# Where the split maxima and the tile transposes stand in the order of a transformer layer

### Which function is being tuned?

```python
def attn(x):
    xh = x.reshape(b, t, H, HD).transpose(0, 2, 1, 3)
    q_c = (xh @ W_DQ.T) @ W_UQ.T
    q_c_norm = rms_norm(q_c, q_norm_w)
    q = concat([q_c_norm, q_c_norm @ W_QR.T])
    kv = (xh @ W_DKV.T) @ W_UKV.T
    k_c, v_c = kv[..., :HD], kv[..., HD:]
    k = concat([rms_norm(k_c, k_norm_w), xh @ W_KR.T])
    scores = q @ k.T * HD ** -0.5 + causal
    return (softmax(scores) @ v_c) @ W_O.T
def ffn(x):
    return gelu(x @ w1 + b1) @ w2 + b2
x = x + attn(layernorm(x))
x = x + ffn(layernorm(x))
```

### What does the change do?

Where a window has one key chunk (qb = 0), the pair's maxima are split directly behind the reduction at the end of the pair's fourth slot, and SyncE issues their transpose in that slot; with more chunks both stay in the first slot of the next pair. The tile transposes of the first norm (x_transpose) are issued one slot later, in all windows: in slots 4, 8, 12 and 16 of the window. Those of the second norm (rows_transpose) are issued one slot sooner unless the window has one chunk: in slots 13, 15, 17 and 19.

```diff
+def maxima_at(g):
+
+    m, qt = divmod(g, 4)
+    if 0 <= m < NP and qt == 3 and qb_of(m) == 0:
+        yield m
+    if 1 <= m <= NP and qt == 0 and qb_of(m - 1) > 0:
+        yield m - 1
...
-                if 1 <= n <= NP and qt == 0:
-                    m = n - 1
+                for m in maxima_at(gs):
                     sy.wait_ge(dv_lo, m + 1)
...
-                for nt in tile_at(gs, 3):
+                for nt in tile_at(gs, 4):
...
-                for wf, tc in ffn_tile_at(gs, 5):
+                for wf, tc in ffn_tile_at(gs, 5 if w % NB == 0 else 4):
                     rows_transpose(wf, tc)
...
-                    if qt == 0 and k == 0 and n >= 1:
+                    if qt == 0 and k == 0 and n >= 1 and qb_of(n - 1) > 0:
                         split_max(n - 1)
...
                         row_max(a // 4)
+                        if qb_of(a // 4) == 0:
+
+                            split_max(a // 4)
```

### What does the profiler show before the change?

One profiled execution on the slowest core, in us unless ns is written; L12 is line 12 of the kernel. 1 busy time (PEld: TensorE's weight loads), 2 busy tenths in 40 slices (PEclk: granted clock), 3 DMA queues, 4 the chain that ended last, 5 costly groups with the idle time before them and its releaser, 6 DMA issues.

```text
span 4459.1 us, 85634 instructions; the slowest of 8 cores (4434.2 to 4459.1 us)
## 1 busy us (share of the span) xinstructions
PE 3790.0 (85%) x30679; PEld 1941.8 (44%) x30679; DVE 1945.9 (44%) x2470; ACT 2012.5 (45%) x2954; POOL 1115.7 (25%) x742
## 2 busy tenths in 40 slices
PE   3467898999789988889878989889978899989988
PEld 2223444444345443444435454444444545444446
DVE  4342535634334463653324364563432446355410
ACT  3343445454334445455443545545434354545431
POOL 5332222211333231121124232221232323102000
PEclk6579999999899999999989999999989999999999
DMA  5579976554577775466467666665566766645344
GB/s 126 115 152 210 188 179 166 147 160 125 160 185 190 193 155 168 125 144 169 115 179 193 191 173 165 151 157 157 130 162 181 181 185 167 173 116 139 130 124 151
DMA packets 700703, 710.87 MB, mean 159 GB/s; under 512 B 495780, under 2 KB 609988, under 8 KB 667528
## 3 DMA queue, kind: packets, MB, share of 16 engines
q1 hardware_dynamic: 609240, 504.50, 44.7%
q0 software_dynamic: 53952, 115.36, 10.8%
q10 hardware_dynamic: 37104, 85.52, 7.3%
HBM read 503.92 MB, written 117.44 MB: 139 GB/s over the span
## 4 chain that ended last, share of the span: by engine, by line
PE 63%; DVE 9%; DMA 8%; ACT 7%; issue 7%; SPq 3%; POOL 1%; ACTq 1%; DVEq 0%; POOLq 0%
PE ps_f L1022 15%; PE ps_t L995 10%; PE ps_f L995 10%; PE ps_s L863 7%; PE ps_t L890 6%; DVE mcol L1183 6%; PE ps_pv L924 4%; PE ps_t L894 4%; ACT p_t L1300 4%; PE ps_l L929 3%; DMA mrow<-mst 2%; DMA x2T<-x2h 1%; DMA xl<-x2s 1%; PE ps_s L951 1%; DMA wst<-W 1%
## 5 line engine op out<-in xcount | busy, mean ns | idle before, releaser
L1183 DVE TENSOR_REDUCE mcol<-ps_s 128x2 f32<-128x1024 f32 (+3 forms) x1280 | 1362.2, 1064 | 1160.9 <-PE ps_s L863 689.3
L1300 ACT ACTIVATE p_t<-ps_t 128x1024 bf16<-128x1024 f32 (+3 forms) x1280 | 1147.1, 896 | 1566.4 <-PE ps_t L894 829.2
L1022 PE MATMUL ps_f<-wst,hT 128*128 128x256 bf16 x8192 | 1039.2, 277 | 0.0
L1022 PEld LDWEIGHTS ps_f<-wst,hT 128*128 128x128 bf16 x8192 | 759.1, 99 | 282.8 <-issue 164.6
L863 PE MATMUL ps_s<-k_sb,qT 64*128 64x512 bf16 (+3 forms) x2560 | 472.6, 361 | 245.7 <-DVE mcol L1183 212.7
L890 PE MATMUL ps_t<-mrow,aux_w 64*128 64x512 bf16 (+3 forms) x2560 | 472.3, 357 | 200.5 <-DMA mrow<-mst 106.1
L995 PE MATMUL ps_f<-x2T,wst 128*128 128x512 bf16 x2048 | 482.7, 390 | 69.2 <-DMA x2T<-x2h 57.1
L1218 DVE TENSOR_REDUCE ms<-sq 128x16 f32<-128x1024 bf16 x120 | 146.4, 1220 | 870.8 <-ACT vtok L1318 870.8
L894 PE MATMUL ps_t<-qT,k_sb 64*128 64x512 bf16 (+3 forms) x2560 | 475.6, 356 | 0.2 <-issue 0.2
L995 PE MATMUL ps_t<-x2T,wst 128*128 128x512 bf16 x2048 | 463.8, 379 | 13.0 <-ACT hT L1411 13.0
L924 PE MATMUL ps_pv<-p_t,v_sb 128*64 128x512 bf16 (+3 forms) x2560 | 469.0, 368 | 0.3 <-ACT p_t L1300 0.3
(11 more groups left out here) (146 smaller groups left out, 2897.3 us busy)
## 6 DMA issues: line engine op xcount, KB each, us to landing
wst<-w_s SPq DMA_DIRECT2D x240, 1024.0 KB, 6.6
xp<-x POOLq DMA_DIRECT2D x128, 256.0 KB, 5.6
x2s<-xp POOLq DMA_DIRECT2D x128, 256.0 KB, 3.4
xr<-x2s SPq DMA_DIRECT2D x64, 512.0 KB, 8.9
y<-xr SPq DMA_DIRECT2D x64, 512.0 KB, 5.2
xl<-x2s SPq DMA_DIRECT2D x62, 512.0 KB, 5.9
xln<-x POOLq DMA_DIRECT2D x60, 512.0 KB, 6.6
v_s<-vtok SPq DMA_DIRECT2D x64, 256.0 KB, 2.8
```

The costliest lines, as they stand in the source:

```text
L1022: i = t.matmul(ps_f[:, tc * 256:(tc + 1) * 256], hT[:, kc * 512 + tc * 128:kc * 512 + (tc + 1) * 128], wst[c % RING][:, kc % 16 * 256:(kc ...
L1183: v.tensor_reduce(out=mcol[n % 2][:].rearrange("p (s c) -> p s c", c=4)[:, 2 * qt:2 * qt + 2, k], in_=ps_s[:].rearrange("p (h c) -> p h c" ...
L1300: a.activation(out=p_t[tb_n % 4][:].rearrange("p (h q) -> p h q", q=512)[:, :, q0:512], in_=ps_t[:].rearrange("p (h q) -> p h q", q=512)[: ...
```

### How fast was the old version?

| | before |
|---|---|
| time, median of 3 runs | 4672.88 us (4671.19 to 4802.15) |
| time of the profiled execution | 4461.01 us |
| its span, slowest core | 4459.1 us (cores 4434.2 to 4459.1) |
| mean granted TensorE clock of the cores | 0.948 to 0.952 of full speed |
| TensorE (PE) matmul busy | 3790.0 us, 85% |
| VectorE (DVE) busy | 1945.9 us, 44% |
| ScalarE (ACT) busy | 2012.5 us, 45% |
| GpSimd (POOL) busy | 1115.7 us, 25% |
| chain that ended last | PE 63%, DVE 9%, DMA 8%, ACT 7%, issue 7%, SPq 3% |

### Did it help?

Run time went down by 1.1%.

| | before | after |
|---|---|---|
| time, median of 7 runs | 4671.19 us (4447.81 to 4802.15) | 4619.69 us (4403.93 to 4817.22) |
| undisturbed runs | 4447.81, 4454.36, 4459.18 us | 4403.93, 4407.59, 4412.0 us |
| ratio of the undisturbed runs | | 0.9886, 95% interval 0.9855 to 0.9917 |
| profiled execution, its time | 4461.01 us | 4407.59 us |
| mean granted clock of the cores | 0.948 to 0.952 | 0.953 to 0.956 |

The kernel is 1.14% faster, some 51 us of the undisturbed 4454.

A forecast was written before the change was run, and what follows sets the result against it. TensorE was taken to bound the kernel, busy 3790 of 4459 us. Maxima (48 to 64 us) and x2T (25 to 30) made 75 to 95 us, less a third about 60: 4613 us, between 4550 and 4675.

The forecast's parts named there:

- 25 to 30 us for x2T: In the twelve stretches with more chunks, second-norm transposes a slot sooner cut 25 to 30 of the first layer's 57.1 us wait.
- 48 to 64 us for the maxima: In the four one-chunk stretches, 3 to 4 us saved at each of 16 waits for the transposed maxima, 106.1 us in all.
- the deduction of a third: Taken off 75 to 95 us for row, weight and key-tile loads close behind and the context's transpose queuing behind the maxima's.
- the split goes out 0.7 us sooner: In one-chunk stretches the split follows the reduction at once, so the maxima's transpose should leave some 0.7 us sooner.
- the tile behind it in the queue: In one-chunk stretches the tile transpose comes behind the maxima's instead of ahead; an undisturbed landing saves about 3 us more.
- the very place from which the prediction took its numbers: Stretch from 1110 to 1300 us: reduction begins at 1140.08, maxima's transpose issued at 1141.61, TensorE goes on at 1147.45.
- the way to a slower kernel: Sooner transposes find x2h unfinished, holding the in-order transfer queue some 2 us at 48 tiles: about 4740 us; slower, chance 0.04.

### Why the prediction held, and where its reasons failed

**Predicted: about 60 us less, 4613 us.** Measured: 4619.69 us, ratio 0.9886, about 51 us. The sum was near, but its two terms were the wrong way round, and that their errors cancelled was luck. (75 to 95 us less a third is 50 to 63, so the 60 stood at the upper end of its own sum.)

**The main cause of the gain is that the second norm's tiles are transposed a slot sooner in the windows with several chunks.** With that alone, the kernel took 0.990 of the time before (interval 0.988 to 0.992), about 45 us; with everything else of the change but that, 0.9976 (0.9955 to 0.9997), about 11 us.

**Predicted: 25 to 30 us for x2T, of which a third would be lost.** This is the mis-sized term: it was put at 17 to 20 us net, where the part alone brought about 45. TensorE's wait for x2T fell by 32.6 us in the mean of the cores. Some of that was lost, as predicted: the burst's first matmul also waits until VectorE has taken the second layer's result out of its bank, and that wait rose by 7.2 us, so TensorE's standstill ahead of the 16 bursts fell by 25.4 us, from 58.1 to 32.7. But more came with it. The bursts, each some 62 us in which TensorE works for 58, became 5.5 us shorter in all: behind the standstill of 4.17 us in window 5, the first 16 matmuls took 6.39 us, where they took 3.61 at full clock, also behind the shorter wait of 1.71. Another 10.4 us were gained in the stretches between the bursts. With only the last of the four tiles sooner, the wait for x2T fell as far and the ratio was 0.9937: this tile ends the wait. The other three bring about 16 us by the difference of the ratios, 6.6 in the profiled executions. A place for it is a pile-up gone from SyncE's queue in two stretches behind windows 5 and 9 (8.3 us); the rest stays open.

**Predicted: 48 to 64 us for the maxima, of which a third would be lost.** What the wait would lose was seen rightly: the wait for the transposed maxima fell from 98.8 to 36.0 us in the mean, 62.8 us. But the deduction of a third was the step that failed: most of it was lost, since with x2T's transposes left in their old slot the rest of the change brought about 11 us (1 to 20 by the interval). It went mainly to the wait for the score maxima's columns, which VectorE writes (mcol). TensorE's waits on core 5 in the last 79 us ahead of window 4's burst, before (us in total, times, longest us):

```profile
PE ps_t L890 <- DMA mrow<-mst: 12.6, 3, 5.0
PE ps_f L995 <- DMA x2T<-x2h: 6.9, 1, 6.9
PE ps_s L863 <- DVE mcol L1183: 4.7, 8, 1.6
```

and in the last 76 us ahead of it, after:

```profile
PE ps_s L871 <- DVE mcol L1191: 17.6, 8, 7.6
PE ps_f L1003 <- DMA x2T<-x2h: 5.2, 1, 5.2
PE ps_t L898 <- DMA mrow<-mst: 3.1, 2, 2.8
```

9.5 us leave the maxima and 12.9 come at mcol. In the mean of the cores, the stretch from the burst before to window 4's own went from 212.7 to 212.1 us, while the maxima's wait in it fell from 11.8 to 2.5 and mcol's rose from 9.1 to 19.7. There TensorE, once let go, meets VectorE, which waits in program order for a row load of the second norm. With that one load freed of its wait (128 rows read from x), mcol's wait fell by 12.7 us of the 34 that had come, and the time by 0.0003 of the ratio, inside its interval (in the profiled executions the cores were 10.2 us faster); so this load is one chain that takes over, and others end close behind it. In the slots behind the burst, the key tiles' transposes (xkT) take the rest: their wait rose from 21.5 to 39.3 us wherever the split was early, and stayed at 20.5 with the split late.

**Predicted: the split goes out 0.7 us sooner, and the tile behind it in the queue is worth about 3 us more at each wait.** Together about right, but the parts were not. Over the maxima of windows 4, 8 and 12 on all cores, the transpose was issued 4.7 us behind the reduction's end in the kernel before and 1.4 us behind it in the changed one, so 3.4 us sooner. The landing became no quicker: 4.1 us in the mean before, 4.5 after. At the very place from which the prediction took its numbers, the transpose went out ahead of the tile and TensorE still went on 6.1 us after the issue, where it was 5.8. With the tile moved behind the maxima but the split late, the landing took 3.6 us and TensorE's wait was 73.8 us in the mean, with both 36.0, and 98.8 before: the slot of the split is the larger part. In the time the split's slot makes no difference that can be told from the intervals (0.9898 and 0.9886). The Trainium skill, page "DMA: Bandwidth & Descriptors", section "Queues, rings and completion order", says that on each DMA engine descriptors are consumed in ring order, though a later one may finish its write before an earlier one. The 5.8 and 6.1 us here don't show the place in the queue to be what sets the landing.

**Predicted as the way to a slower kernel: transposes moved sooner hold SyncE's queue until x2h is there.** They do wait more. (Two us at 48 tiles are 96 us, which add up to 4769 us and not to the 4740 that was named.) The queue's waits for x2h after, at the row loads (103.8 us before) and at x2T's transposes (31.6 us before):

```profile
SPq L714 <- POOL x2h L548: 142.9, 28, 8.0
...
SPq L722 <- POOL x2h L548: 91.8, 23, 6.8
```

This hardly reached TensorE: its waits for weights are 23.0 us over the whole kernel in the mean of the cores, and were 20.7.

### What carries over to other kernels?

A wait is worth what stands behind it. Ahead of a long stretch that one engine alone fills, most of a wait came back here (25.4 of 32.6 us), and the slow clock after it as well; in a stretch where several chains end at nearly the same time, taking the longest wait away handed most of its time to the next. So size each removed wait by the second latest arrival at that place, and don't take one discount for all.

### What was not expected of the hardware?

- A standstill of 4.17 us ahead of a burst costs more than itself: the first 16 matmuls ran at a granted clock of 0.57 in the mean of their stretch and took 6.39 us in place of 3.61.
- The issue of a DMA transpose isn't of one length. It is 1.17 to 1.24 us in 57% of the rows of the kernel before (all cores), and 6.09, 7.60 and 4.98 us for three behind a weight load, from 1617 to 1642 us on core 5; meanwhile SyncE issues nothing else. Of the 512 transposes of the first norm's tiles, 155 took over 3 us to issue before, and 16 after the change. Why they stretch isn't shown.
